# Attention: the second half of the probabilities is cast to fp16 by VectorE, not ScalarE

## The edit

The ScalarE list loses the cast of half 1. The VectorE list gets it, at the end of each sample's work: behind `k_lower` for even n, behind `v_lower` and `residual` for odd n. The cast of half 0 stays on ScalarE, `p_lower` of both halves on GpSimd. The waits of the cast are the same as before.

```diff
@@ ScalarE, attention_pass
                     if b == 1 and a1 <= ahead:
                         v_upper(i1, u1)
-                    p_upper(ii, n, 1)
                     if ahead == 0:
@@ VectorE
+            def p_upper(ii, n, half):
+                g = ii * 4 + n
+                since(dve, exp_ready[half], g + 1)
+                since(dve, pv_done[half], g - 1)
+                nc.vector.tensor_copy(p_hi[2 * (n % 2) + half], p32[half]).then_inc(p_upper_ready[half], 1)
@@ VectorE, attention_pass
                         if not (first and u == 0):
                             residual(ip, up)
+                    p_upper(ii, n, 1)
                     if ahead == 0:
```

## What the kernel has to compute

```python
q = jnp.einsum('oc,bcn->bon', Wq, Q) + bq[None, :, None]
k = jnp.einsum('oc,bcn->bon', Wk, K) + bk[None, :, None]
v = jnp.einsum('oc,bcn->bon', Wv, V) + bv[None, :, None]
energy = jnp.einsum('bcn,bcm->bnm', q, k)
attention = jax.nn.softmax(energy, axis=-1)
out = jnp.einsum('bcm,bnm->bcn', v, attention)
return gamma * out + V
```

## Baseline

| | |
|---|---|
| time, median of 3 runs | 861.32 us (859.85 to 862.24) |
| the profiled execution | 860.75 us, span 858.9 us |
| busy over the span: PE, DVE, ACT, POOL | 634.9, 617.5, 374.2, 386.0 us |
| busy from 280 to 300 us, in the attention: PE, DVE, ACT, POOL | 16.46, 12.78, 17.07, 15.17 of 20.00 us |
| GpSimd `p_lower` (L516) x64 | 136.2 us, idle before it 64.8 us, ended by ScalarE's cast |
| ScalarE `p_upper` (L1114) x64 | 66.6 us, idle before it 0.7 us |
| ScalarE `exp` (L1108) x64 | 65.6 us, idle before it 13.0 us |

### Its profile

How to read it: one execution, slowest core, us unless ns; L and a number is a source line. 1 busy time by engine, 2 the same in 40 slices (tenths; PEclk the granted TensorE clock), 3 DMA queues, 4 the chain that set the end, 5 groups by cost and what they waited for, 6 DMA issues and landing times.

```text
span 858.9 us, 13706 instructions
## 1 busy us (share of the span) xinstructions
PE 634.9 (74%) x4488; PEld 369.3 (43%) x4488; DVE 617.5 (72%) x1210; ACT 374.2 (44%) x475; POOL 386.0 (45%) x365
## 2 busy tenths in 40 slices
PE   0540166787887888764599999989999419999997
PEld 0530143545444464553255444444444215444443
DVE  0899878465656656587767877877876379999991
ACT  0662277888888878862121121121121023333331
POOL 6846502677676767752311111111110065766641
PEclk9775579898999979896699999999999858999999
DMA  5833731121212212127020000000000000211211
GB/s 160 341 147 146 262 105 37 37 78 52 76 52 64 63 49 75 31 87 245 25 74 1 0 0 0 0 0 0 1 25 1 0 0 13 82 53 49 61 50 62
DMA packets 35828, 55.94 MB, mean 65 GB/s; under 512 B 6240, under 2 KB 20576, under 8 KB 35280
## 3 DMA queue, kind: packets, MB, share of 16 engines
q1 hardware_dynamic: 31648, 37.19, 13.8%
q0 software_dynamic: 4144, 18.29, 6.1%
HBM read 30.94 MB, written 18.22 MB: 57 GB/s over the span
## 4 chain that ended last, share of the span: by engine, by line
DVE 37%; issue 22%; PE 18%; POOL 16%; ACT 3%; DMA 2%; DVEq 1%; POOLq 1%; SPq 0%; ACTq 0%
PE PS L936 11%; POOL H L516 10%; DVE h_blk L1601 3%; DVE XG L1674 3%; DVE XG L1675 3%; DVE XG L1282 2%; DVE H L1286 2%; DVE mixed L1703 2%; POOL qa_all L576 2%; DVE w_gu L1318 1%; DVE ln L1610 1%; DVE qa_all L1574 1%; DVE qa_all L1573 1%; DVE H L1590 1%; POOL w_down L479 1%
## 5 line engine op out<-in xcount | busy, mean ns | idle before, releaser
L936 PE MATMUL PS<-w_gu,mixed 128*128 128x464 f16 (+1 forms) x1152 | 229.8, 359 | 2.2 <-DVE mixed L1583 2.2
L516 POOL TENSOR_TENSOR H<-H 128x1024 f16<-128x1024 f32 x64 | 136.2, 2130 | 64.8 <-ACT H L1114 64.8
L936 PEld LDWEIGHTS PS<-w_gu,mixed 128*128 128x128 f16 x1152 | 112.9, 98 | 109.5 <-issue 2.8
L1370 DVE TENSOR_REDUCE mixed<-PS 128x2 f32<-128x1024 f32 x64 | 78.0, 1218 | 41.5 <-PE PS L755 38.8
L988 PE MATMUL PS<-w_down,qa_all 128*128 128x512 f16 (+1 forms) x352 | 105.7, 382 | 0.0
L576 POOL TENSOR_TENSOR qa_all<-qa_all,a_blk 128x512 f32<-128x512 f32 x16 | 16.9, 1057 | 172.9 <-DVE qa_all L1504 172.9
L1192 ACT ACTIVATE mixed<-PS,sc 128x464 f32<-128x464 f32 (+1 forms) x48 | 30.6, 637 | 107.2 <-PE PS L936 107.2
L1108 ACT ACTIVATE H<-PS 128x1024 f32<-128x1024 f32 x64 | 65.6, 1025 | 13.0 <-PE PS L780 11.1
L1590 DVE SCALAR_TENSOR_TENSOR H<-PS,sc,mixed 128x464 f32 (+3 forms) x48 | 33.3, 694 | 50.7 <-ACT mixed L1192 50.6
L799 PEld LDWEIGHTS PS<-mixed,H 128*128 128x128 f16 x1536 | 56.7, 101 | 27.4 <-issue 23.4
L988 PE MATMUL PS<-w_down,mixed 128*128 128x512 f16 (+1 forms) x176 | 67.0, 381 | 0.0
(11 more groups left out here) (183 smaller groups left out, 1237.2 us busy)
## 6 DMA issues: line engine op xcount, KB each, us to landing
H<-XG SPq DMA_DIRECT2D x192, 32.0 KB, 1.9
wt_scratch<-H SPq DMA_DIRECT2D x10, 512.0 KB, 2.7
H<-in_x SPq DMA_DIRECT2D x16, 256.0 KB, 5.3
qa_all<-in_ctx_in SPq DMA_DIRECT2D x16, 256.0 KB, 2.8
x_scratch<-H SPq DMA_DIRECT2D x16, 256.0 KB, 2.0
xt_scratch<-H SPq DMA_DIRECT2D x16, 256.0 KB, 3.4
xg<-x_scratch SPq DMA_DIRECT2D x16, 256.0 KB, 2.7
out_y<-xg SPq DMA_DIRECT2D x16, 256.0 KB, 2.0
```

The lines of the kernel that those rows point to most:

```text
L516: nc.gpsimd.tensor_tensor(p_lo[slot], p32[half], p_hi[slot], ALU.subtract).then_inc(p_lower_ready[half], 1)
L936: last = nc.tensor.matmul(PS[:, 2 * w + slot, 0:w_n], a[u][:, jt * P:(jt + 1) * P], b[:, cc:cc + w_n], start=(k == 0), stop=(k == 3 * NT - 1))
L1370: nc.vector.tensor_reduce(nmx[:, c:c + 2], PS[:, 0:2, :], AX_X, ALU.max, negate=True).then_inc(maxima_ready[half], 1)
```

## Expected

The prediction took one loop through several engines, none full, to set the attention's step time. A 1.6 us later cast per pair, times 16 pairs, adds 26 us, little taken off for end passes: 886 us, range 875 to 903.

## On the chip

Change in run time: +3.8%.

893.62 us (median of 4, 892.93 to 895.18) against 860.59 us before (median of 4, 859.79 to 862.24): ratio 1.0384, 95% interval 1.0361 to 1.0406. The kernel became slower by 33.0 us. The span of the profiled execution went from 858.9 to 891.4 us.

The account below looks back on a forecast made before the run.

Parts of the forecast that it names:

- main term: Attention loop: the half-1 cast, queued behind VectorE's other work, ends later; 16 pairs x 1.6 us = 26 us slower.
- The direction: Whole kernel: slower by over 0.3%, given a chance of 0.91.
- What counts is when the half-1 cast ends: Attention loop: GpSimd's p_lower of half 1 idles 3.07 us, released by the cast, starting 0.08 us after it.
- The cast's own time: Half-1 cast on VectorE, 128x1024: 0.69 us, from 0.52 ns per element between two measured VectorE operations.
- The dearer case: Half-1 cast on VectorE at the rate of the 128x1024 reduction: 1.22 us each, 43 us in all.
- The path of the loop: Attention, per sample: half-1 cast, p_lower, split_max, maxima_to_rows, rows_out, then the half-1 exponential in ScalarE's order.
- The delay per pair of samples: Half-1 casts end 1.13 us late (odd sample), 0.53 us late (even); taken as 1.6 us for the two.
- the sum: Attention: 32 samples make 16 pairs, all delay lies in the loop, so 16 x 1.6 = 26 us.
- I take off little for the first and last pass: First and last pass: some work ahead of the cast is missing, so a little less delay; no size given.
- ScalarE's freed time: ScalarE in attention: the 1.04 us per sample taken off it mostly becomes more idling ahead of rows_out.
- The opposite case: ScalarE's queue, the busiest, sets the period: 1.04 us less in 32 samples saves 33 us, 828 us; faster 0.06.

## Looking back

### Why the prediction was right in its main term and where it fell short

The main cause of the 33.0 us: the cast of half 1 ends later, because it stands behind v_lower and residual (odd samples) and behind k_lower (even samples) in VectorE's queue, and its end is in the loop that sets the pace of the attention: GpSimd's p_lower, the split of the maxima behind it, TensorE, ScalarE's exponential, and the next cast. With the cast left on VectorE but moved ahead of those three, the kernel took 849.96 us, 43.7 us less than the 893.62 of the change and 10.6 us less than the 860.59 of before. The idle time before GpSimd's p_lower follows the total time through all the kernels run, within 2 us of the change in time: 64.8 us at 860.6, 99.0 at 893.6, 53.7 at 850.0.

- The direction, slower, and the range, 875 to 903 us, held. The forecast was 886 us, 7.6 below the 893.62 measured.
- "What counts is when the half-1 cast ends": this held. In the trace of the changed kernel GpSimd waits 4.11 us for the cast in an odd sample where it waited 3.07, and starts 0.08 us after the cast.
- The cast's own time, put at 0.69 us from the slope of two other VectorE operations: the median of the 32 casts is 0.683 us. The dearer case, 1.22 us, did not occur in the steady state (at most 0.685 us from 150 to 380 us). A cast that met an operation of GpSimd took longer: 1.34 and 1.72 us in the last pass, and 1.21 us in an even sample of the kernel with the cast moved ahead. The Trainium skill, page "VectorE: DVE Perf Modes", section "The perf-mode tier table (the rule you actually need)", puts fp32 copies in SBUF at the 2x rate and reductions at the 1x rate. The trace agrees, though this copy also converts to fp16: 0.683 us for 1,024 elements cast, 1.219 us for 1,024 reduced.
- The path of the loop was right in one sample of two. It was said to go from TensorE's rows of the maxima through ScalarE's `rows_out` and, behind that in ScalarE's order, to the exponential of half 1. In the odd samples the exponential does follow in ScalarE's order without a wait. In an even sample of the kernel before it waited 0.40 us for TensorE's transposed scores, which stand behind the rows of the maxima in TensorE's queue, and in the changed kernel, at the lower clock, 1.24 us. So TensorE's matmuls are in the loop there, and with them its clock.
- The delay per pair of samples, put at 1.6 us: at full clock a pair went from 14.72 to 16.20 us, 1.48 us more, 1.03 in the odd sample and 0.44 in the even one (each read to 0.01 us). With only the even samples' casts on VectorE the kernel took 871.1 us, so the odd ones carry more than twice the share of the even ones, 22.5 to 10.5 us of the whole, with what the clock adds to either.
- The step that failed is the sum: 16 x 1.6 us was taken as the whole, all samples at one TensorE clock. It lacked a term. The longer loop leaves TensorE idle, ahead of the rows of the maxima, for 2.51 us in the odd samples (2.07 before) and for 1.2 to 2.1 us in the even ones (at most 1.04 before), and every second pair then ran at a granted clock of 0.81: 17.88 us in place of 16.20. Two score matmuls took 1.04 us in place of 0.60 and the projection of K 1.76 in place of 1.07, both ahead of the cast. With 12 filler matmuls per sample, whose results nobody reads, in the idle stretch the clock stayed at 1.00, the pairs at 16.2 to 16.3 us, and the kernel took 884.1 us: 9.5 us are the clock's. The kernel before had lost some too: its 11 pairs from 174.6 to 338.8 us exceed 14.72 us by 2.2 us in all.
- "I take off little for the first and last pass" also missed, in sign. Of 884.1 - 860.6 = 23.5 us, plus those 2.2 us, 16 x 1.48 = 23.7 explains all but 2, and the last pass shows more, not less: from the residual base (the sum that GpSimd prepares for the residual, once per pair) of the last pair but one to that of the last it took 15.73 us before and 18.42 after, at granted clocks of 0.78 and 0.81. One of the two casts in that stretch took 1.34 us, and the first one behind it 1.72 us. How much of that is the casts and how much the layernorm work mixed in there was not taken apart.
- ScalarE's freed time became idling, as forecast, but more of it before the exponential (13.0 to 43.2 us) than ahead of rows_out, where the forecast had put most of it (22.6 to 42.1 us).
- The opposite case, ScalarE's queue setting the period, 828 us, did not come. ScalarE was the busiest engine there, with 12.48 of 14.72 us in a pair, and taking 1.04 us per sample off it brought nothing by itself: it waits inside the loop. Even with the cast placed first the gain is 10.6 us, not 33, and at full clock it lies in the odd samples, whose cast ends earlier: 7.87 us became 7.25, while the even ones went from 6.87 to 6.77.

### What to carry to other kernels

Follow the loop from one iteration to the same point of the next, and price a moved operation by when it ends there, not by how long it takes or how full the two engines are: a cast a third faster cost 33 us at the end of a queue and gained 10.6 us placed ahead of k_lower, v_lower and residual. When an operation goes to another queue, try each place in that queue, and first the one at which its input has just become ready. When a change lengthens TensorE's idle stretches, read the granted clock by iteration and expect more than the delay itself; filler matmuls pay only where they fit in the idle time (1.45 us of them per sample gained 9.5 us where it was 2.1 to 2.5 us, and lost 2.3 us where it was 1.04 us in every second sample).

### What the runs showed of the hardware that was not expected

- The granted clock locked on to the loop: in the kernel after, pairs of 16.20 us at 1.00 and of 17.88 us at 0.81 alternate from 176 to 363 us. The low stretches run at 1.2 GHz, half of 2.4: a 512-column matmul goes from about 0.38 to 0.63 us. Right before a drop TensorE had been idle for 2.08 us, behind a pair in which it was busy for 11.0 of 16.2 us; the 2.51 us idle in that pair's odd sample had brought none. What it takes for a drop was not worked out. The Trainium skill, page "TensorE: Matmul & The Clock Gate", section "What's actually happening", says that the clock has these two levels and that recent activity decides between them. The trace agrees with both: matmuls whose results nobody used kept it at 1.00.
- A VectorE cast that meets a GpSimd operation is held, not slowed a little. GpSimd's p_lower ran from 400.14 to 402.28 us, the cast from 401.10 to 402.82, 1.72 us instead of 0.68; with the cast first in the queue it took 1.21 us and ended 0.55 us after GpSimd. The Trainium skill, page "SBUF — State Buffer", section "Who interferes with whom", says that VectorE's two-port modes, casts among them, and GpSimd exclude each other on a shared port pair for the whole instruction. Both traces agree, but for one thing: the held cast ended 0.54 to 0.55 us behind GpSimd's operation, 0.13 us less than the 0.68 us that a cast takes alone. The hold is why the even samples gained next to nothing from the earlier place.

The cast that was held, in the timeline of the kernel after:

```profile
400.14 2.14 POOL L516 TENSOR_TENSOR H<-H 128x1024 f16<-128x1024 f32 x1
401.10 1.72 DVE L1394 CAST H<-H 128x1024 f16<-128x1024 f32 x1 [1.47 <-ACT H L1108]
```
